# Experts' inner dimension in 22 chunks of 125 instead of 128

## The edit

The chunk is 125 wide, so that 22 chunks hold 2750 instead of 2816 inner columns. The weight tiles of the first stage are 16 x 125 wide and are addressed by the expert's number times 250. Silu, product, transposes and their copy work on 125 columns or rows; the stationary operand of each transpose has 125 columns. The stored tile keeps 128 rows, of which VectorE zeroes rows 96 to 127 of both buffers once, ahead of the stage; the copies then overwrite rows 96 to 124. W3 keeps 128 rows per chunk, three of them zero. The register table holds the expert's number instead of 256 times it, and TensorE's sequencer multiplies.

```diff
+HC = 125
-    w12_l = dt("w12_l", [HCH, KC, 128, 2048], F32, kind="ExternalInput").ap()
+    w12_l = dt("w12_l", [HCH, KC, 128, 16 * HC], F32, kind="ExternalInput").ap()
...
-                    r = e.transpose(tp[:, o:o + 128], hid[n % 4][:, j * 128:(j + 1) * 128], i128b[:])
+                    r = e.transpose(tp[0:HC, o:o + 128], hid[n % 4][:, j * 128:j * 128 + HC], i128b[:])
...
-                    v = e.snap(reg_e[i], min_val=0, max_val=1792)
+                    v = e.snap(e.snap(reg_e[i], min_val=0, max_val=7) * (2 * HC))
...
-                        r = e.matmul(pp[:, po:po + 256],
+                        r = e.matmul(pp[:, po:po + 2 * HC],
                                      xgT[:, k * SLOTS + i * 128:k * SLOTS + (i + 1) * 128],
-                                     w12[c % 2][k][:, bass.ds(v, 256)],
+                                     w12[c % 2][k][:, bass.ds(v, 2 * HC)],
...
-                            v = e.snap(e.snap(reg_e[i], min_val=0, max_val=1792) * 2)
+                            v = e.snap(e.snap(reg_e[i], min_val=0, max_val=7) * 512)
...
-                e.copy(hst[g % 2][:, 0:w], tp[:, 0:w]).then_inc(a_ev, 1)
+                e.copy(hst[g % 2][0:HC, 0:w], tp[0:HC, 0:w]).then_inc(a_ev, 1)
...
+            e.wait_ge(v_hz, 2)
...
-                e.activation(sil[n % 2][:].rearrange("p (j s) -> p j s", j=2)[:, 0:w, :],
-                             hv[:, 0:w, 0:128], AF.Silu).then_inc(a_sil, 1)
+                e.activation(sil[n % 2][:].rearrange("p (j s) -> p j s", j=2)[:, 0:w, 0:HC],
+                             hv[:, 0:w, 0:HC], AF.Silu).then_inc(a_sil, 1)
...
+            for i in range(2):
+                e.memset(hst[i][96:128, :], 0.0).then_inc(v_hz, 1)
...
-                e.tensor_tensor(hid[n % 4][:].rearrange("p (j s) -> p j s", j=2)[:, 0:w, :],
-                                sil[n % 2][:].rearrange("p (j s) -> p j s", j=2)[:, 0:w, :],
-                                hv[:, 0:w, 128:256], ALU.mult).then_inc(v_hid, 1)
+                e.tensor_tensor(hid[n % 4][:].rearrange("p (j s) -> p j s", j=2)[:, 0:w, 0:HC],
+                                sil[n % 2][:].rearrange("p (j s) -> p j s", j=2)[:, 0:w, 0:HC],
+                                hv[:, 0:w, HC:2 * HC], ALU.mult).then_inc(v_hid, 1)
```

More of the change, by code:

```diff
@@ L173, in build_nc @@
         xgT = at("xgT", [128, KC * SLOTS], BF16, A_XG)
-        w12 = [[at(f"w12_{s}_{k}", [128, 2048], BF16, A_W12[s] + k * 4096) for k in range(KC)]
+        w12 = [[at(f"w12_{s}_{k}", [128, 16 * HC], BF16, A_W12[s] + k * 4096) for k in range(KC)]
                for s in range(2)]
@@ L228, in build_nc @@
         p_h, p_tp, a_sil, a_ev, v_hid = sem("p_h"), sem("p_tp"), sem("a_sil"), sem("a_ev"), sem("v_hid")
+        v_hz = sem("v_hz")
         p_y, v_y, v_cmb = sem("p_y"), sem("v_y"), sem("v_cmb")
@@ L1098, in route @@
                                                 gt[0:1, 0:NBLK], ALU.is_ge, ALU.add))
-                e.tensor_scalar(tab[0:1, 0:NBLK], gt[0:1, 0:NBLK], 256.0, None, ALU.mult).then_inc(v_rt, 1)
+                e.tensor_scalar(tab[0:1, 0:NBLK], gt[0:1, 0:NBLK], 1.0, None, ALU.mult).then_inc(v_rt, 1)
                 e.wait_ge(a_e2, 1)
@@ L1257 @@
     wg_r = np.ascontiguousarray(Wg.reshape(8, 8, 128).transpose(2, 1, 0).reshape(128, 64))
-    HPAD = HCH * 128
+    HPAD = HCH * HC
     W1p = np.zeros((E, HPAD, D), np.float32)
@@ L1265 @@
     W3p[:, :, :2730] = W3
-    w12 = np.stack([W1p, W2p], 0).reshape(2, E, HCH, 128, 8, 128)
-    w12_l = np.ascontiguousarray(w12.transpose(2, 4, 5, 1, 0, 3)).reshape(HCH, 8, 128, 2048)
+    w12 = np.stack([W1p, W2p], 0).reshape(2, E, HCH, HC, 8, 128)
+    w12_l = np.ascontiguousarray(w12.transpose(2, 4, 5, 1, 0, 3)).reshape(HCH, 8, 128, 16 * HC)
+    W3p = np.pad(W3p.reshape(E, 2, 512, HCH, HC), ((0, 0),) * 4 + ((0, 128 - HC),))
     w3_l = np.ascontiguousarray(
-        W3p.reshape(E, 2, 512, HCH, 128).transpose(1, 3, 4, 0, 2)).reshape(2, HCH, 128, 4096)
+        W3p.transpose(1, 3, 4, 0, 2)).reshape(2, HCH, 128, 4096)
     inv_freq = 1.0 / (10000.0 ** (np.arange(0, 64, 2, dtype=np.float64) / 64.0))
```

## What the kernel has to compute

```python
xn = _layernorm(x, axis=-1)
x = x + attention(xn, Wq, Wk, Wv, Wo) + ffn(xn, Wg, W1, W2, W3)

# ffn, per token
gate_logits = jnp.einsum('bsd,ed->bse', x, Wg)
top_v, top_i = jax.lax.top_k(gate_logits, 2)
gating = jax.nn.softmax(sparse_logits, axis=-1)   # over the two chosen
h1 = jnp.einsum('bsd,ehd->bseh', x, W1)
h2 = jnp.einsum('bsd,ehd->bseh', x, W2)
hidden = silu(h1) * h2
expert_out = jnp.einsum('bseh,edh->bsed', hidden, W3)
return jnp.einsum('bsed,bse->bsd', expert_out, gating)
```

## The kernel as it stood

| | before |
|---|---|
| time, median of 3 | 2186.88 us (2183.9 to 2202.77) |
| the profiled execution's own time | 2187.62 us |
| its span, slowest core | 2185.7 us |
| TensorE matmuls busy (PE) | 1917.6 us, 88% of the span |
| TensorE weight loads busy (PEld) | 1355.8 us, 62% |
| VectorE busy (DVE) | 1040.2 us, 48% |
| ScalarE busy (ACT) | 737.0 us, 34% |
| share of the first-stage matmuls in the chain that ended last | 32% |
| bytes moved by the queues | 390.38 MB |

### Its profile

How to read it: one execution, slowest core, us unless ns; L and a number is a source line. 1 busy time by engine, 2 the same in 40 slices (tenths; PEclk the granted TensorE clock), 3 DMA queues, 4 the chain that set the end, 5 groups by cost and what they waited for, 6 DMA issues and landing times.

```text
span 2185.7 us, 43684 instructions; the slowest of 8 cores (2173.0 to 2185.7 us)
## 1 busy us (share of the span) xinstructions
PE 1917.6 (88%) x17111; PEld 1355.8 (62%) x17111; DVE 1040.2 (48%) x2000; ACT 737.0 (34%) x1449; POOL 239.4 (11%) x353
## 2 busy tenths in 40 slices
PE   3898889997799989996999999999998999589960
PEld 2554347752368756995999989999996444234320
DVE  4877898467999522221222222222222555355644
ACT  1452149953279864332333323333332000000000
POOL 3002210000000000100111101010100000011105
PEclk8999999997999999998999999999999999899985
DMA  8873556688155597788787877887875578999998
GB/s 192 185 166 76 128 122 109 109 99 135 22 111 104 122 314 186 144 172 193 147 161 145 162 152 148 158 150 156 151 154 193 171 263 267 327 326 313 317 325 271
DMA packets 131160, 390.38 MB, mean 179 GB/s; under 512 B 13828, under 2 KB 48388, under 8 KB 123924
## 3 DMA queue, kind: packets, MB, share of 16 engines
q0 software_dynamic: 39024, 172.15, 44.9%
q1 hardware_dynamic: 67524, 142.56, 20.6%
q10 hardware_dynamic: 24416, 72.88, 9.9%
HBM read 449.63 MB, written 130.94 MB: 266 GB/s over the span
## 4 chain that ended last, share of the span: by engine, by line
PE 70%; DMA 14%; DVE 10%; issue 2%; ACT 2%; POOL 1%; SPq 0%; POOLq 0%; DVEq 0%; ACTq 0%
PE pp L767 32%; PE pp L797 12%; DVE cmx L1115 7%; DMA hq<-hid_d 5%; PE pp L628 4%; PE pp L541 4%; PE pp L615 3%; PE pp L589 3%; DMA hid_d<-hst 3%; PE pp L707 3%; PE pp L575 2%; DMA xt<-x 2%; PE pp L749 2%; DMA w<-w_b 1%; DMA out<-ya 1%
## 5 line engine op out<-in xcount | busy, mean ns | idle before, releaser
L767 PE MATMUL pp<-w,xgT 128*128 x6864 | 801.8, 273 | 1.0 <-DVE rs L1179 1.0
L767 PEld LDWEIGHTS pp<-w,xgT 128*128 128x128 bf16 x6864 | 655.3, 98 | 71.7 <-issue 1.5
L1189 DVE TENSOR_TENSOR hid<-sil,pp 128x256 bf16<-128x256 f32 (+1 forms) x440 | 182.1, 414 | 645.0 <-ACT sil L906 645.0
L797 PE MATMUL pp<-w,hq 128*128 x1716 | 386.9, 388 | 56.8 <-DMA hq<-hid_d 31.3
L1115 DVE TENSOR_REDUCE cmx<-pp 128x1 f32<-128x512 f32 (+3 forms) x640 | 350.2, 602 | 71.7 <-PE pp L589 38.8
L872 ACT ACTIVATE pt<-pp 128x512 bf16<-128x512 f32 (+3 forms) x640 | 300.2, 539 | 134.5 <-PE pp L631 83.7
L906 ACT ACTIVATE sil<-pp 128x256 f32<-128x256 f32 (+1 forms) x440 | 166.0, 378 | 530.2 <-PE pp L767 529.6
L797 PEld LDWEIGHTS pp<-w,hq 128*128 128x128 bf16 x1716 | 169.7, 100 | 273.7 <-issue 83.7
L589 PE MATMUL pp<-ka,qa 128*128 128x512 bf16 (+3 forms) x640 | 222.6, 364 | 46.1 <-DVE cmx L1115 29.5
L628 PE MATMUL pp<-qa,ka 128*128 128x128 bf16 x2176 | 217.2, 220 | 0.0
L1215 DVE TENSOR_TENSOR yac<-yac,pp 128x512 f32<-128x512 f32 x234 | 158.1, 686 | 112.8 <-PE pp L797 111.1
(11 more groups left out here) (117 smaller groups left out, 1192.8 us busy)
## 6 DMA issues: line engine op xcount, KB each, us to landing
w<-w_l POOLq DMA_DIRECT2D x176, 512.0 KB, 16.8
w_b<-w_l POOLq DMA_DIRECT2D x44, 1024.0 KB, 11.2
w<-w_b ACTq DMA_DIRECT2D x34, 1024.0 KB
hid_d<-hst SPq DMA_DIRECT2D x110, 256.0 KB, 10.6
hq<-hid_d SPq DMA_DIRECT2D x36, 768.0 KB
hq<-hid_d SPq DMA_DIRECT2D x36, 640.0 KB
y_d<-yac ACTq DMA_DIRECT2D x18, 1024.0 KB, 21.9
w<-w_b SPq DMA_DIRECT2D x10, 1024.0 KB
```

What stands on the lines that cost most here:

```text
L767: r = e.matmul(pp[:, po:po + 256], xgT[:, k * SLOTS + i * 128:k * SLOTS + (i + 1) * 128], w12[c % 2][k][:, bass.ds(v, 256)], start=k == 0, ...
L797: r = e.matmul(pp[:, bank * 512:(bank + 1) * 512], hq[n_quad % 3][:, ho:ho + 128], w3[s % 2][c][:, bass.ds(v, 512)], start=c == 0, stop=c ...
L1189: e.tensor_tensor(hid[n % 4][:].rearrange("p (j s) -> p j s", j=2)[:, 0:w, :], sil[n % 2][:].rearrange("p (j s) -> p j s", j=2)[:, 0:w, :] ...
```

## Expected

The prediction took TensorE to bound the kernel where the change acts. From 2187 us it subtracted 17 us for fewer moving columns and added 9 us for slower transpose loads, giving 2179 us, with 2165 to 2198 us holding 8 times in 10.

## Measured

Run time went down by 0.82%.

Over eight executions of each kernel on the same chip the ratio of the changed kernel to the kernel before is 0.9918, with a 95% interval of 0.9895 to 0.9942. On the median of before in that comparison, 2187.56 us, that is 17.9 us less (12.7 to 23.0 us), about 2170 us. The plain median of all eight executions of the changed kernel is 2175.65 us; three of them ran with one die at a lower granted clock, and the ratio leaves these out. The profiled execution took 2174.22 us, with a span of 2172.3 us on its slowest core.

What follows compares the result with a forecast made beforehand.

Steps and rivals of the forecast that it cites:

- TensorE bounds the stage: First expert stage: TensorE's rows are back to back, 1.86 us per pair of token blocks; ScalarE and VectorE wait for it.
- The gain of 17 us: First-stage matmuls: 250 instead of 256 moving columns take 2.5 ns less each, over 6864 matmuls 17 us, all on the path.
- The slower loads: Transposes' stationary loads: 125 columns may lose a fast form of full bf16 loads, growing each load by about 41 ns.
- The price of 9 us for the slower loads: Second transpose load of each pair, behind a transpose: perhaps half exposed, 429 times 20 ns, 9 us lost.
- another step: Weight load under each first-stage matmul: its 98 ns is less than 104 ns, so it should still hide.
- Small terms: Second-stage matmuls, 39 register multiplications per chunk and two zeroings cost nothing visible; VectorE and ScalarE get 2% shorter off the path.

## Afterwards

### Why the prediction was right, and which step missed

**The main cause.** The kernel became 0.8% faster (ratio 0.9918, 0.9895 to 0.9942) because TensorE moves 250 instead of 256 columns in each of the 6864 first-stage matmuls, and their pace goes by columns: each takes 106.7 instead of 109.2 ns from start to start. With the moving columns cut to 250 but the weight transfers and register of before kept, the ratio was 0.9906 (0.9866 to 0.9946), and a pair of token blocks (16 such matmuls and two transposes) took 1820.8 ns, as in the changed kernel (1820.9 ns), against 1858.3 ns before. So neither the 2.3% fewer bytes nor the addressing sets the pace; that they move the whole time by a few microseconds is not excluded by that interval.

**TensorE bounds the stage: right.** The prediction said that the matmuls of the first expert stage stand back to back and that what they save is saved by the kernel. They did before and after; the pair's pace fell from 1858.3 to 1820.9 ns, and 858 blocks, or 429 pairs' worth, make 429 x 37.4 ns = 16.0 us. The stage as a whole became 15.3 us shorter on the mean of the cores, and the second stage stayed at 438 to 439 us. The ratio's 17.9 us (12.7 to 23.0 us) holds both figures. Two readings beside this were off and changed nothing: the stage runs from about 850 to 1670 us, not 900 to 1720 us, and ScalarE needs not 0.4 us of a pair but 0.62 us, 378 ns of silu and a quarter of a copy of 986 ns, which is still far below 1.86 us.

**The gain of 17 us: right, from a reading that was a little off.** The prediction split a pair of 1.86 us into 1.69 us for 16 matmuls and 0.17 us for two transposes, took 105.6 ns for a matmul, and priced 6 of 256 columns at 2.5 ns. But the row of a load starts with the matmul before its own: the 0.17 us hold one large matmul and one transpose (109.2 + 55.8 ns), the 1.69 us the other transpose and 15 large ones. A large matmul took 109.2 ns and a transpose 55.8 ns. The price of 6 columns is hardly touched by this: measured were 109.2 - 106.7 = 2.5 ns, and 6864 x 2.5 ns = 17 us.

The Trainium skill, page "TensorE: Matmul & The Clock Gate", section "Back-to-back issue gap", gives N / 2.4 + 2.5 ns for the gap of an isolated single matmul at the full clock; the estimate by it is 109.2 ns for 256 columns, 106.7 for 250 and 55.8 for 128. The trace agrees to 0.1 ns in all three. The same section of the Trainium skill tells that a stream of loads and matmuls of 128 columns runs at about 81 ns each; here, two at a time in a stream of larger ones, such a matmul took 55.8 ns, and the measurement decides.

**The slower loads: their rows grew as forecast.** The prediction read off the f32 loads that a transpose's weight load of 125 columns might lose a fast form and grow by 41 ns; its row grew from 98 to 137 ns. It also said that the first load of each pair hides behind a large matmul: right, its spacing stayed at the 106.7 ns of that matmul.

The Trainium skill, same page, section "Weight-path perf modes — Fast Weight Load (FWL) and DoubleRow", says that the fast load is on when the number of weights is 128 and the type is not FP32. The trace agrees: 137 ns with 125 columns, 98 ns again when all 128 were loaded.

**The price of 9 us for the slower loads: this step missed.** The prediction took the second load of each pair as half exposed, 429 x 20 ns. Measured were 2.5 ns per pair, 1 us in all: with 256 columns moving and only the transpose loads narrowed, a pair took 1860.8 instead of 1858.3 ns and the time was unchanged (ratio 0.9983, 0.9964 to 1.0003). The error was to take the length of a weight-load row, and its growth by 41 ns, for the time in which the load blocks. A load with a row of 137 ns holds its matmul back for 58.3 ns only, and the matmul that runs meanwhile, the first transpose of the pair, takes 55.8 ns, so 2.5 ns stick out: the row of the second transpose's matmul grew from 219 to 222 ns. With both matmuls cut to 64 columns (28.3 ns, and half of the tokens' hidden values left out) the same load stuck out by 29 ns: a pair took 1794.5 ns with the narrow load and 1765.4 ns with the full one.

The same error had no consequence in another step: the prediction argued that the 98 ns of a full load hide under a first-stage matmul of 104 ns (106.7 ns as measured). They would hide under far less, since with matmuls of 64 columns and full loads the spacing was 29.2 ns.

**The forecast.** The sum of 2187 us before, 17 us gained and 9 us lost gave 2179 us. With the measured 1 us in place of the 9 us the sum is 2171 us, and the ratio gives 2170 us (2165 to 2175). So the 9 us for the loads was the term that was too large, by 8 us, and the range of 2165 to 2198 us was wide enough to hold the time all the same.

**Small terms: right.** The prediction put the two zeroings of the staging buffers, the second stage, the register multiplications and the narrower work of ScalarE and VectorE at nothing visible. VectorE's two zeroings stood in the row `MEMSET hst<- 32x512 uint32 x2` with 1.02 us on core 0, between its last addition of the stage before and its first product of this one, and the product then waited 2.81 us for ScalarE. ScalarE's wait for the store of the staging tile was 30.5 us before and 29.6 us after. The wait of TensorE for the hidden product, where a store of the staging tile came late, was 19.3 us before and 20.4 us after on the mean of the cores. Silu on ScalarE went from 166.0 to 165.3 us busy, the product on VectorE from 182.1 to 180.8 us, off the path.

### What to carry to other kernels

In a stage of back-to-back matmuls, padding in the moving dimension costs its share of columns even at two per cent, and trimming it pays in full; here 6 columns gave 2.5 ns, so count columns times 0.417 ns at the full clock first. A stationary operand of 125 instead of 128 columns loads slower, but what counts is the pace from start to start, not the length of the load's row: the load costs only what exceeds the matmul that runs before its own. Put such loads behind matmuls of 128 columns or more, where one cost 2.5 ns, and zero-pad them to 128 where the matmuls are short; with 64 columns that saved 29 ns per pair. A row of the load engine starts with the matmul before its own, so a split of a stretch by these rows is off by one matmul.

### What the runs showed that was not expected

A load of 125 bf16 columns holds its matmul back for 58.3 ns, the same behind a matmul of 56 ns as behind one of 28 ns; one of 128 columns for 29.2 ns at most. The narrow load is the shorter one by columns and takes at least about twice as long. The lengths of their rows, 137 and 98 ns, differ by 39 ns and both are far above these times. The hold does not show where one would look for it: the next load after the narrow one still followed after 55.8 ns, and the delay stood one spacing later and in the row of the matmul that waited.

The Trainium skill, page "TensorE: Matmul & The Clock Gate", section "LDWEIGHTS (loading the stationary operand)", gives columns / 1.2 ns, by which 125 columns are estimated at 104 ns. In this case's traces, at the 2.4 GHz level, the load blocked for 58.3 ns, so the measurement decides.
